# Attention and output projection: moving the projection into the attention's block

**Profile.** The page is one execution under the profiler, slowest core; times in us unless marked ns, Lnnn a source line. Parts: engine busy times, 40 slices in busy tenths (PEclk is TensorE's granted clock), DMA queues, the critical chain, the costliest instruction groups (busy, mean ns, idle before and its releaser), DMA issues. The chain is left out here.

```text
span 1960.6 us, 36442 instructions
## 1 busy us (share of the span) xinstructions
PE 1672.6 (85%) x11472; PEld 1029.0 (52%) x11473; DVE 1168.4 (60%) x1727; ACT 851.1 (43%) x1613; POOL 316.3 (16%) x512
## 2 busy tenths in 40 slices
PE   4697999999996996738799389999999999999946
PEld 3464666666665885613799234444444444444415
DVE  4673222222223775663556279989989899899713
ACT  2321222222223331303444037777777777777730
POOL 1201121211213440010640101111111111111100
PEclk9998999999998997869899669999999999999978
DMA  5440111111112121138353334444444434444126
GB/s 157 154 147 24 43 45 45 45 45 43 48 38 84 56 62 57 60 117 305 121 170 106 77 57 74 81 83 83 78 76 74 73 73 82 84 81 79 21 70 209
DMA packets 108936, 168.04 MB, mean 86 GB/s; under 512 B 22852, under 2 KB 69956, under 8 KB 108460
## 3 DMA queue, kind: packets, MB, share of 16 engines
q1 hardware_dynamic: 98284, 137.87, 27.2%
q0 software_dynamic: 10560, 28.85, 6.4%
HBM read 119.59 MB, written 46.55 MB: 85 GB/s over the span
## 5 line engine op out<-in xcount | busy, mean ns | idle before, releaser
L1698 ACT ACTIVATE prob<-ps_attn 128x512 f32<-128x512 f32 x1024 | 555.9, 595 | 251.4 <-PE ps_attn L1642 182.4
L1724 DVE TENSOR_REDUCE top<-ps_attn 128x2 f32<-128x1024 f32 x512 | 601.1, 1219 | 89.1 <-PE ps_attn L1618 59.8
L1635 PE MATMUL ps_attn<-q_stack,k_stack 54*128 54x512 f32 (+3 forms) x1408 | 260.1, 410 | 43.6 <-ACT prob L1698 12.3
L1635 PEld LDWEIGHTS ps_attn<-q_stack,k_stack 54*128 54x128 f32 x1408 | 118.2, 185 | 312.3 <-ACT prob L1698 268.5
L1655 PE MATMUL ps_attn<-prob,v_stage 128*32 128x512 f32 x2048 | 274.5, 608 | 0.2 <-ACT prob L1698 0.2
L1611 PE MATMUL ps_attn<-k_stack,q_stack 52*128 52x512 f32 (+3 forms) x1408 | 215.8, 383 | 43.4 <-DMA tri_by_key<-in_tri_by_key 32.0
L1293 DVE TENSOR_TENSOR hidden<-silu,ps_routed 128x512 f32<-128x512 f32 x72 | 49.5, 688 | 214.1 <-PE ps_routed L1221 214.1
L1611 PEld LDWEIGHTS ps_attn<-k_stack,q_stack 52*128 52x128 f32 x1408 | 129.4, 193 | 65.7 <-DMA tri_by_key<-in_tri_by_key 32.5
L1221 PE MATMUL ps_routed<-wg,rows_t 128*128 x288 | 137.5, 600 | 1.2 <-ACT rows_t L1260 0.7
L1230 PE MATMUL ps_routed<-wd,hidden_t 128*128 x576 | 136.2, 379 | 1.0 <-DVE hidden_t L1298 1.0
L1221 PE MATMUL ps_routed<-wu,rows_t 128*128 x288 | 135.6, 593 | 0.0
(11 more groups left out here) (282 smaller groups left out, 2494.3 us busy)
## 6 DMA issues: line engine op xcount, KB each, us to landing
k_stack<-k_dram SPq DMA_DIRECT2D x192, 128.0 KB
y_rows_dram<-y_rows SPq DMA_DIRECT2D x72, 128.0 KB, 1.7
xn_rows_dram<-xn_stage SPq DMA_DIRECT2D x64, 128.0 KB, 1.7
wi_raw<-in_wi SPq DMA_DIRECT2D x8, 1024.0 KB, 5.6
wo_raw<-in_wo SPq DMA_DIRECT2D x8, 1024.0 KB
q_dram<-qk_part SPq DMA_DIRECT2D x16, 512.0 KB, 3.6
k_dram<-qk_part SPq DMA_DIRECT2D x16, 512.0 KB, 4.4
q_stack<-q_dram SPq DMA_DIRECT2D x64, 128.0 KB
```

The costliest lines, as they stand in the source:

```text
L1635: last = T.matmul(ps[:, banks[h], a - half * 512:b - half * 512], ks[s][tile, side, kb * P:(kb + 1) * P].bitcast(F22), qs[s][tile, a:b].bi ...
L1698: nc.scalar.activation(prob[kb % 2][:, c, :], ps[:, SCORE_BANKS[u % 3], :], ACT.Exp, scale=UNIT[c % 2]).then_inc(exp_ready, 1)
L1724: V.reduce_max(top[:, half, :, qb], ps[:, 2 * half:2 * half + 2, :], AX.X).then_inc(s1_read, 1)
```

**Timings so far.**

| | us |
|---|---|
| three timed runs | 1967.91 median (1966.39 to 1972.24) |
| the profiled execution, its own time | 1962.41 |
| its span, first to last instruction | 1960.6 |
| last copy of the attention starts (L1762) | 1886.95 |
| sums loaded for the projection, DMA issued (L1790) | 1891.76 |
| first matmul of the projection (L1845) | 1909.23 |
| last adds of the projection start (L1830) | 1955.82 |

**Reference program.**

```python
probs = jax.nn.softmax(scores, axis=-1)
out = jnp.einsum('bhqk,bkhd->bqhd', probs, v).reshape(B, L, D)
return out @ Wout + bout
```

**Modification.** The function `project_out` is gone, and its work is spread over the end of `attention`. Batches 0 to 2 have their sums read while pair 24 runs, one inverse on DVE behind the reductions of pair 25 (ahead of that pair's copy), and the inverse rows loaded by SP right behind the `maxima` of pairs 26, 27 and 28, into two tiles left over from the experts (`raw_i`, `raw_o`) and a new one. The rows of `o` of these batches are loaded into the ring slots that pairs 28 to 30 leave. DVE multiplies them in pair 30 (batch 0) and pair 31 (batches 1 and 2). TensorE issues output tiles 0 to 6 between the blocks of pair 31, and tiles 7 to 31 behind its last `values`; results take banks 0 to 3, two tiles to a bank. Batch 3 has two late parts, 14 heads and the last pair's two heads, each with its own sums, inverse, store and loads. DVE adds two tiles at once (`add_out`, 128x512), and ScalarE issues 16 output stores of 256 KB, each behind its add. SP's and DVE's loops end earlier: the last 8 pairs are written out instead of 4.

The diff, cut to what is spoken of:

```diff
--- before.py
+++ after.py
@@ -1424,8 +1424,13 @@
 EXP_BASE = 4
 
 
-def attention(nc, signals, X, v, q_dram, k_dram, bias_dram, o_dram, s_dram, route, y_dram, w, const):
-
+def attention(nc, signals, X, v, q_dram, k_dram, bias_dram, o_dram, s_dram, r_dram, route, y_dram, w, const, spare, w_out, out):
+
+    EARLY = BATCH - 1
+    HPT = HEADS // HC
+    OUT_UNITS = NT // 2
+    BESIDE = QT - 1
+    LATE_HEADS = (HEADS - 2, 2)
     UNITS = 2 * QT
     SCORES = 4 * QT
     with phase(nc, signals) as stack:
...
+        wo = m.sb("w_out1", [P, HC, D])
+        sums = m.sb("o_sums", [EARLY * 2 * HEADS, 512])
+        inverse = m.sb("o_inverse", [EARLY * 2 * HEADS, 512])
+        late = [(m.sb(f"late_sums{n}", [heads * QT, P]), m.sb(f"late_inverse{n}", [heads * QT, P])) for n, heads in enumerate(LATE_HEADS)]
+        late_rows = m.sb("late_rows", [P, HC, SEQ])
+        inv = [spare[0][:], spare[1][:].rearrange("p (c a) d -> p c (a d)", c=HC)]
+        inv += [m.sb(f"o_inverse_rows{b}", [P, HC, SEQ])[:] for b in (2, 3)]
+        o_rows = [ks[b][:] for b in range(EARLY)]
+        wo_loaded, sums_loaded, inverse_ready, inverse_stored = (
+            m.sem("w_out1_loaded"), m.sem("sums_loaded"), m.sem("inverse_ready"), m.sem("inverse_stored"))
+        o_loaded, inv_loaded, o_ready = m.sems("o_loaded", EARLY), m.sems("inv_loaded", EARLY), m.sem("o_ready")
+        late_loaded = m.sems("late_loaded", 2)
+        y_done, y_read, out_stored = m.sem("out1_done"), m.sem("out1_read"), m.sem("out_stored")
...
@@ -1528,17 +1547,87 @@
                 if p == 1:
                     maxima(0, 0)
 
-            def body(p, s, turn, more=2):
-                if more:
-                    maxima(p + 1, (s + 1) % RING)
-                if not isinstance(p, int):
-                    sp.wait_ge(pv_done, p * QT + QT + 2)
-                    load(p + RING, s)
+            def body(p, s):
+                maxima(p + 1, (s + 1) % RING)
+                sp.wait_ge(pv_done, p * QT + QT + 2)
+                load(p + RING, s)
                 store(p, s)
 
-            over_pairs(sp, body)
-            for s in range(2):
-                sp.wait_ge(o_stored[s], STORES * (1 + PAIRS // 2))
+            def load_rows(b):
+                sp.dma_start(o_rows[b], o_dram[b * D:(b + 1) * D, :].rearrange("(c p) t -> p c t", p=P)).then_inc(o_loaded[b], 16)
+
+            def load_inverse(b):
+                for c in range(HC):
+                    h0 = b * HEADS + c * HPT
+                    src = r_dram[h0:h0 + HPT, :].unsqueeze(1).to_broadcast([HPT, HD, SEQ])
+                    sp.dma_start(inv[b][:, c, :], src).then_inc(inv_loaded[b], 16)
+
+            def late_parts(n):
+                if n == 0:
+                    return ((0, 0, P), (1, 0, P - 2 * HD))
+                return ((1, P - 2 * HD, P),)
+
+            def late_heads(n):
+                h0 = EARLY * HEADS + n * LATE_HEADS[0]
+                return slice(h0, h0 + LATE_HEADS[n])
+
+            def load_late_sums(n):
+                sp.dma_start(late[n][0][:], s_dram[late_heads(n), :].rearrange("h (a t) -> (h a) t", t=P)).then_inc(sums_loaded, 16)
+
+            def load_late_rows(n):
+                for c, a, b in late_parts(n):
+                    r0 = EARLY * D + c * P
+                    sp.dma_start(late_rows[a:b, c, :], o_dram[r0 + a:r0 + b, :]).then_inc(late_loaded[n], 16)
+
+            def load_late_inverse(n):
+                sp.wait_ge(inverse_ready, n + 2)
+                sp.dma_start(r_dram[late_heads(n), :].rearrange("h (a t) -> (h a) t", t=P), late[n][1][:]).then_inc(inverse_stored, 16)
+                sp.wait_ge(inverse_stored, 16 * n + 32)
+                for c, a, b in late_parts(n):
+                    h0 = EARLY * HEADS + c * HPT
+                    src = r_dram[h0 + a // HD:h0 + b // HD, :].unsqueeze(1).to_broadcast([(b - a) // HD, HD, SEQ])
+                    sp.dma_start(inv[EARLY][a:b, c, :], src).then_inc(late_loaded[n], 16)
+
+            with sp.Fori(0, EARLY * 2) as j:
+                for s in range(RING):
+                    body(j * RING + s, s)
+            for s in range(RING):
+                p = EARLY * 8 + s
+                maxima(p + 1, (s + 1) % RING)
+                if s == 0:
+                    for n in range(2):
+                        sp.wait_ge(o_stored[n], STORES * (1 + EARLY * 4))
+                    sp.dma_start(sums[:], s_dram[0:EARLY * HEADS, :].rearrange("h (a t) -> (h a) t", t=512)).then_inc(sums_loaded, 16)
+                    sp.dma_start(wo[:], w_out).then_inc(wo_loaded, 16)
+                if s == 1:
+                    sp.wait_ge(inverse_ready, 1)
+                    sp.dma_start(r_dram[0:EARLY * HEADS, :].rearrange("h (a t) -> (h a) t", t=512), inverse[:]).then_inc(inverse_stored, 16)
+                if s == 2:
+                    sp.wait_ge(inverse_stored, 16)
+                    load_inverse(0)
+                if s == 3:
+                    load_inverse(1)
+                sp.wait_ge(pv_done, p * QT + QT + 2)
+                load(p + RING, s)
+                store(p, s)
+            for s in range(RING - 1):
+                p = PAIRS - RING + s
+                maxima(p + 1, s + 1)
+                if s == 0:
+                    load_inverse(2)
+                sp.wait_ge(pv_done, p * QT + QT + 2)
+                load_rows(s)
+                store(p, s)
+            for n in range(2):
+                sp.wait_ge(o_stored[n], STORES * (1 + PAIRS // 2 - n))
+            load_late_sums(0)
+            load_late_rows(0)
+            load_late_inverse(0)
+            store(PAIRS - 1, RING - 1)
+            sp.wait_ge(o_stored[1], STORES * (1 + PAIRS // 2))
+            load_late_sums(1)
+            load_late_rows(1)
+            load_late_inverse(1)
 
...
@@ -1667,6 +1756,19 @@
                     first(p + d, (p + d) % RING, u)
                 second(p, s, kb, 1)
 
+            def out_tile(t):
+                if t == 0:
+                    pe.wait_ge(wo_loaded, 16)
+                    pe.wait_ge(s1_read, PAIRS * UNITS + 2)
+                if t % QT == 0:
+                    pe.wait_ge(o_ready, t // QT + 1 + t // (EARLY * QT))
+                if t % 2 == 0 and t >= 8:
+                    pe.wait_ge(y_read, t // 2 - 3)
+                for c in range(HC):
+                    last = T.matmul(ps[:, t // 2 % 4, t % 2 * D:t % 2 * D + D], inv[t // QT][:, c, t % QT * P:(t % QT + 1) * P], wo[:, c, :],
+                                    start=(c == 0), stop=(c == HC - 1))
+                last.then_inc(y_done, 1)
+
...
@@ -1679,9 +1781,13 @@
                     scores(p, s, kb, more)
                     if kb > 0:
                         values(p, s, kb - 1)
+                        if p == PAIRS - 1:
+                            out_tile(kb - 1)
                     elif p > 0:
                         values(p - 1, (p - 1) % RING, QT - 1)
             values(PAIRS - 1, (PAIRS - 1) % RING, QT - 1)
+            for t in range(BESIDE, NT):
+                out_tile(t)
 
...
@@ -1699,6 +1805,10 @@
                                              scale=UNIT[c % 2]).then_inc(exp_ready, 1)
 
             over_pairs(act, body)
+            for u in range(OUT_UNITS):
+                act.wait_ge(y_read, u + 1)
+                act.dma_start(out[:, 2 * u:2 * u + 2, :], X[:, 2 * u:2 * u + 2, :]).then_inc(out_stored, 16)
+            act.wait_ge(out_stored, OUT_UNITS * 16)
 
@@ -1751,102 +1861,67 @@
                 maximum(1, u)
             maxima(0, 0, 0, 2)
 
-            def body(p, s, turn, more=2):
+            def divide(b):
+                dve.wait_ge(o_loaded[b], 16)
+                dve.wait_ge(inv_loaded[b], 16 * HC)
+                V.tensor_tensor(inv[b], o_rows[b], inv[b], ALU.mult).then_inc(o_ready, 1)
+
+            def divide_late(n, parts):
+                dve.wait_ge(late_loaded[n], 16 * 2 * len(parts))
+                for c, a, b in parts:
+                    last = V.tensor_tensor(inv[EARLY][a:b, c, :], late_rows[a:b, c, :], inv[EARLY][a:b, c, :], ALU.mult)
+                last.then_inc(o_ready, 1)
+
+            def add_out(u):
+                dve.wait_ge(y_done, 2 * u + 2)
+                dve.wait_ge(rows_used, 2 * u + 4)
+                V.tensor_tensor(X[:, 2 * u:2 * u + 2, :].rearrange("p a d -> p (a d)"), ps[:, u % 4, :],
+                                X[:, 2 * u:2 * u + 2, :].rearrange("p a d -> p (a d)"), ALU.add).then_inc(y_read, 1)
+
+            def keep_o(p, s):
+                dve.wait_ge(pv_done, p * QT + QT + 2)
+                dve.wait_ge(o_stored[s % 2], (p // 2) * STORES + STORES)
+                V.tensor_copy(osb[s % 2][:], ps[:, 6, :]).then_inc(o_read, 1)
+
+            def body(p, s, more=2):
                 for kb in range(1, QT):
                     maxima(p, s, kb, more)
                 add_expert_rows(p, s % 2)
                 if more:
-                    maxima(p + 1, (s + 1) % RING, 0, 2 if more == 2 and not isinstance(p, int) else more - 1)
```

(42 more changed lines are left out.)

70 lines of the change are left out of this document (1 added, 69 removed).

**After the run.** New time over old: 0.9842, so faster.

The changed kernel takes 1934.75 us (median of 4 runs, 1933.13 to 1939.67) beside 1967.15 for the kernel before on the same chip: a ratio of 0.9842, 95% interval 0.9818 to 0.9867. Its profiled execution took 1933.13 us with a span of 1931.3, so the span fell by 29.3 us where the prediction's sum had 37.0.

What follows compares the result with a forecast made beforehand. The projection was taken as a chain of transfers with engines mostly waiting. Replacing its 73.65 us, pair 31's copy at 1895.85 plus 27.8 gave a 1923.6 us span, 37.0 less; against median 1967.91 that is 1931 us, range 1919 to 1945.

Steps and rivals of the forecast that it cites:

- the forecast case's own range: Whole kernel: 1924 to 1937 us around the forecast 1931, for the case given chance 0.70.
- signs by which the forecast was to fail: Pairs 26 to 30 grow, pair 31's copy waits for DVE's late multiply, or PE idles long before tile 24.
- Behind the copy of pair 31: Tiles 7 to 31, waits ahead of tiles 16 and 24, last add and remaining end: 27.8 us from copy to span's end.
- C: Start of pair 31's copy: 1886.95 us before, forecast to move by 2.6 and 6.3 to 1895.85.
- the estimate of 4.3 for two engines: Last two heads' repeated rows: 128 KB on two DMA engines plus 2 us fixed, 4.3 us instead of the 4.0 priced.
- The slow-second-part rival: Behind pair 31's copy: three dependent transfers at 7.17 us each, tile 24 11.5 us later, 1942 us; chance 0.13.
- Pair 25: DVE's 3.35 us inverse ahead of pair 25's copy, 0.73 us free: PE loses 2.6 us, ends 0 and 3.7.
- Repeated rows of pairs 26 to 28: Their issue fits SP's 5.7 us idle: 0 us if the DMA queue is empty at `load`, otherwise 1.4 us a pair.
- The rival on SyncE's queue: Pairs 26 to 28: about 6 us of repeated rows delay the maxima, 9 us lost in all, 1940 us; chance 0.08.
- Tiles in pair 31: Seven output tiles between pair 31's blocks, each paid in full at 0.9 us: 6.3 us.
- The lower end, 1.5: Pair 31: PE's 0.69 us idle per block moves and covers the seven tiles, leaving 7 times 0.21, 1.5 us.
- First late part: Its chain ahead of pair 31's copy ends at 1893.2, 2.7 us ahead of the copy, so it costs nothing.

Runs made afterwards that it cites:

- Held stores: Changed kernel with ScalarE's first output store held until the second late part's rows landed: rows land after 4.89 us, 27.44 us from pair 31's copy to the end.
- one DMA a head: Changed kernel with the last two heads' repeated rows as two DMAs, not one: rows land after 3.98 us, 25.74 us from pair 31's copy to the end.
- The shorter inverse: Changed kernel with pair 25's inverse on 128 partitions of 384 instead of 96 of 512: copy 24 to copy 25 25.31 us, pairs 25 and 26 together 47.85.
- five of the edits: Changed kernel with, singly, repeated rows later, one DMA a head, tiles behind pair 31, tiles in mid-block, or stores held: 22.81 to 22.97 us between copies 26 and 27.
- tiles in mid-block: Changed kernel with pair 31's tiles between a block's two score halves: copy 30 to 31 26.24 us; 22.50 with the first late multiply also moved behind the copy.
- the mid-block kernel with the late multiply ahead of the copy and the one without: Changed kernel with pair 31's tiles between score halves, first late multiply left ahead of the copy or moved behind it: copy 30 to 31 26.24 and 22.50 us.

**Why the prediction came out as it did.**

The time was forecast as 1931 us and is 1934.75, inside the forecast case's own range, though the profiled span fell 7.7 us less than the sum had it. One of the signs by which the forecast was to fail also came: pairs 26 to 30, from the copy of pair 25 to that of pair 30, grew by 5.0 us. By the sum's steps:

- **Behind the copy of pair 31** (27.8 forecast, 27.61 measured) the chain was as described: a short wait ahead of tile 16 (1.4 forecast, 0.53 measured) and tile 24 at C + 17.1 instead of C + 16.9. That the total fits so well is luck. The repeated rows took 6.69 where 4.0 and 1.0 for the stores were priced, but the links ahead of them were 1.2 faster (SyncE asked for them 9.1 behind C, not 10.4), and the stretch behind the last add took 2.6 and not 3.36. The sum has a slip as well: it puts the 1.0 on the 15.9 at which PE is free, where the late part's 15.6 and 1.0 make 16.6. Held stores and one DMA a head show that the stores and the two-engine transfer are both in the 6.69; the estimate of 4.3 for two engines is 0.6 below the 4.89 of the transfer alone. The slow-second-part rival, 7.17 us for each of three transfers, had one such transfer and not three. (The 192 to 201 GB/s that it quotes are of the stretches behind its 6.69 us transfer.)
- **Pair 25** (2.6, measured 3.7 by the copy of pair 26; the copy of pair 25 itself is 3.2 late, as was said). The wait was right, 2.55. What the sum left out is what follows a wait: the half clock. The shorter inverse shows it: 0.8 us less work gave back 1.7. With the same code the two pairs cost 3.6 to 6.3 over the kernel before, so that the profile shown here is one of the cheap ones.
- **Repeated rows of pairs 26 to 28** (0, measured 3.7 and 0.7). This step failed. It named its own condition, that the DMA queue is empty when `load` comes, and for batch 0 it is not: the share is 0.62 at 137 GB/s in the first 2 us of the load (0.22 at 33 in the kernel before). The rival on SyncE's queue had the place and the mechanism half right (6 us of transfer against 5.7 of idle time, and maxima that come late, in part at their issue); but what is late are the maxima one pair on, behind the load between, and only for one pair of the three, and not in every profile: the interval from copy 26 to copy 27 grew by 3.7 and 2.4 us in the two profiles of the changed kernel, and by nothing in five of the edits.
- **Tiles in pair 31** (6.3, measured 7.2). The place was right, but a tile between two groups of the attention's matmuls costs 1.06, where eight in a row take 0.88 each (7.07 for 32 matmuls); why a lone one is longer was not tested. The lower end, 1.5 for tiles in the idle gap, is what the tiles in mid-block reach within 0.6 (2.1) once the late multiply is out of the way.
- **First late part** ("nothing"). It held, for a wrong reason. The repeated rows, priced 4.0 with an upper end of 7.17, took 9.2 from the end of their second issue (1890.62 to 1899.83). That few were in flight did not make them short. The copy was late enough to hide that, at 1903.69 and not near 1896. With the tiles moved it is not: 3.7 us lie between the mid-block kernel with the late multiply ahead of the copy and the one without.
- **1.4 us** of the 7.7 lie ahead of pair 24, where nothing was changed.

The median is closer than the profile because the profiled execution of before was 5.5 us below the median from which the forecast started, 1967.91, and the one of after only 1.6 below its own: against that median the change is 33.2 us (32.4 against the 1967.15 of four runs), on spans 29.3. So 3.9 us of the closeness of the median are luck.
